# Cutting each pair of mask sums in two, one half behind each attention block

## What was changed

`conv` takes a list of halves. In each pair but the last of a group, the first block's matmuls of the mask sum stand between the two attention blocks and the second block's behind them; the waits for the tile go with the first half. In the last pair of a group of attention, and before the loop, both halves stand together as before.

```diff
-            def conv(c):
+            def conv(c, hs=(0, 1)):
                 g, q = c
                 k = CONV_AT[c]
-                tile_wait(pe, ("conv", k))
-                if g == 0:
-                    pe.wait_ge(xl16_done, q + 1)
+                if hs[0] == 0:
+                    tile_wait(pe, ("conv", k))
+                    if g == 0:
+                        pe.wait_ge(xl16_done, q + 1)
                 acc = attn_ps if g == 0 else conv_ps
-                for h in range(2):
+                for h in hs:
...
+                whole = p % PG == PG - 1
                 attn(2 * p)
+                if not whole:
+                    for c in AFTER[p]:
+                        conv(c, (0,))
                 attn(2 * p + 1)
                 for c in AFTER[p]:
-                    conv(c)
+                    conv(c, (0, 1) if whole else (1,))
```

## The computation

```python
h = maximum(layernorm(x), 0)                 # x: 4096 x 256
type_sum = adj @ h                           # adj: 4096 x 4096, of 0 and 1
attn_a = sigmoid(concat([type_sum, h], 1) @ Wa.T + ba)
attn_b = sigmoid(concat([type_sum, h], 1) @ Wb.T + bb)
hw = h @ W_sa
scores = (hw @ a_left)[:, None] + (hw @ a_right)[None, :]
e = where(adj != 0, exp(-leaky_relu(scores, 0.01)), 0)
x_a = (e / (sum(e, 1) + 1e-5)) @ hw
x_b = adj @ (h @ W_gcnb) + b_gcnb
out = x + sigmoid(attn_a * x_a + attn_b * x_b)
```

## Where the time went without the edit

| | before |
|---|---|
| time, median of 3 runs | 674.5 us (673.79 to 675.12) |
| profiled execution, its own time | 673.97 us |
| its span in the trace | 672.2 us |
| TensorE matmul busy | 642.6 us, 96% |
| VectorE busy | 514.3 us, 77% |
| ScalarE busy | 397.1 us, 59% |
| GpSimd busy | 379.9 us, 57% |
| granted TensorE clock, 100 to 640 us | 1.00 |

### Its profile

How to read it: one execution, slowest core, us unless ns; L and a number is a source line. 1 busy time by engine, 2 the same in 40 slices (tenths; PEclk the granted TensorE clock), 3 DMA queues, 4 the chain that set the end, 5 groups by cost and what they waited for, 6 DMA issues and landing times.

```text
span 672.2 us, 8971 instructions
## 1 busy us (share of the span) xinstructions
PE 642.6 (96%) x2967; PEld 435.1 (65%) x3016; DVE 514.3 (77%) x926; ACT 397.1 (59%) x603; POOL 379.9 (57%) x204
## 2 busy tenths in 40 slices
PE   4599899999999999999999999999999999999996
PEld 2144477667676676666667677667666676666785
DVE  3976799767787687858867599797976787566695
ACT  5576658465664645637556476573854565654663
POOL 5555455545465445654466456865485547545494
PEclk9699899999999999999999999999999999999999
DMA  8698965776677766956587555975688667776340
GB/s 331 212 338 307 367 221 191 258 225 215 192 257 266 225 193 221 331 199 201 206 271 276 171 176 187 330 250 187 192 274 274 215 191 238 247 246 193 122 157 32
DMA packets 45982, 154.35 MB, mean 230 GB/s; under 512 B 6256, under 2 KB 6896, under 8 KB 45936
## 3 DMA queue, kind: packets, MB, share of 16 engines
q1 hardware_dynamic: 22464, 79.70, 35.4%
q10 hardware_dynamic: 23472, 74.09, 32.9%
HBM read 149.56 MB, written 4.21 MB: 229 GB/s over the span
## 4 chain that ended last, share of the span: by engine, by line
PE 93%; DMA 3%; DVE 2%; issue 1%; POOL 1%; ACT 1%; ACTq 0%; DVEq 0%
PE attn_ps L792 17%; PE attn_ps L793 17%; PE attn_ps L794 17%; PE conv_ps L776 16%; PE conv_ps L775 14%; PE post_ps L818 2%; PE post_ps L820 2%; PE post_ps L819 2%; PE attn_ps L775 1%; DMA xin<-in_x 1%; PE attn_ps L776 1%; DMA raw<-in_adjt 1%; PE post_ps L862 1%; DMA wst<-in_wsat 1%; DVE junk L584 1%
## 5 line engine op out<-in xcount | busy, mean ns | idle before, releaser
L364 POOL TENSOR_TENSOR esum<-esum,g_all 128x1024 f32<-128x1024 f32 x120 | 295.1, 2459 | 241.5 <-DVE g_lo L624 240.2
L624 DVE TENSOR_TENSOR g_lo<-g_all,g_hi 128x1024 fp32r<-128x1024 f32 x128 | 196.7, 1536 | 81.1 <-ACT g_hi L447 80.6
L447 ACT ACTIVATE g_hi<-g_all 128x1024 fp32r<-128x1024 f32 x128 | 135.2, 1056 | 186.6 <-PE attn_ps L794 174.5
L792 PE MATMUL attn_ps<-g_hi,x_hi 128*128 128x512 f32 x508 | 209.0, 411 | 1.5 <-DVE s_lo L632 1.5
L793 PE MATMUL attn_ps<-g_hi,x_lo 128*128 128x512 f32 x508 | 198.6, 391 | 0.0
L794 PE MATMUL attn_ps<-g_lo,x_hi 128*128 128x512 f32 x508 | 198.4, 390 | 0.0
L617 DVE SCALAR_TENSOR_TENSOR g_all<-e_ps,cap,raw 128x512 f32<-128x512 f32 x256 | 178.9, 739 | 17.8 <-ACT e_ps L440 12.8
L440 ACT ACTIVATE e_ps<-lbc,nr 128x512 f32<-128x512 f32 x256 | 166.0, 678 | 21.3 <-DVE g_all L617 12.6
L776 PE MATMUL conv_ps<-raw,xl 128*128 128x512 bf16 x448 | 174.3, 389 | 3.5
L775 PE MATMUL conv_ps<-raw,xh 128*128 128x512 bf16 x403 | 157.7, 391 | 2.6 <-DMA raw<-in_adjt 2.6
L792 PEld LDWEIGHTS attn_ps<-g_hi,x_hi 128*128 128x128 f32 x508 | 95.4, 188 | 25.1 <-issue 1.9
(11 more groups left out here) (84 smaller groups left out, 474.7 us busy)
## 6 DMA issues: line engine op xcount, KB each, us to landing
raw<-in_adjt SPq DMA_DIRECT2D x128, 512.0 KB, 4.6
raw<-in_adjt ACTq DMA_DIRECT2D x128, 512.0 KB, 3.6
xres<-in_x SPq DMA_DIRECT2D x8, 512.0 KB, 6.5
xin<-in_x ACTq DMA_DIRECT2D x14, 256.0 KB, 6.0
xg<-in_x SPq DMA_DIRECT2D x7, 512.0 KB, 6.8
out<-xres SPq DMA_DIRECT2D x7, 512.0 KB, 3.9
lbc<-l_scratch ACTq DMA_DIRECT2D x8, 256.0 KB, 5.5
wraw<-in_weights ACTq DMA_DIRECT2D x1, 514.0 KB, 6.9
```

The source lines that it names most:

```text
L364: pool.tensor_tensor(s, s, src, ALU.add).then_inc(esum_done, 1)
L447: act.activation(g_hi[:, p % RH, :, :], g_all[:, p % RG, :, :], ACT.Copy).then_inc(ghi_done, 1)
L624: dve.tensor_tensor(g_lo[:, p % RH, :, :], g_all[:, p % RG, :, :], g_hi[:, p % RH, :, :].bitcast(F32), ALU.subtract).then_inc(glo_done, 1)
L792: pe.matmul(attn_ps[:, f, :], x_hi[:, j, cols], hi, start=(j == 0), stop=False)
```

## Timing with the edit

Change in run time: +0.59%.

The changed kernel takes 677.9 us (median of 9 runs, 675.76 to 679.02) and the kernel before, measured beside it, 673.79 us (9 runs): ratio 1.0059, 95% interval 1.0042 to 1.0075. It is about 4.1 us slower. The span of the profiled execution grew from 672.2 to 676.1 us.

What follows compares the result with a forecast made beforehand. The prediction took TensorE to bound the kernel, with no matmul added or removed; 92 cuts at 0 to 0.02 us gave 0 to 1.8 us, estimated at 0.7 us, and nothing else reaching the end: 675.2 us, from 673.6 to 677.2 us.

Steps and rivals of the forecast that it cites:

- TensorE bounds the loop, and no wait is there to be won: Main loop: 512-column matmuls follow without a gap, so almost no wait that another order could take away.
- Its two waits that the prediction named: TensorE over the whole span: 1.5 us for s_lo and 2.6 us for an adjacency tile, once each.
- the price of a cut: 92 cut mask pairs: one more entry and return each, 0 to 0.02 us; 0 to 1.8 us in all, estimated 0.7.
- The 0.229 us that the prediction took as the plain pace: Main loop: eleven matmul steps from 335.21 to 337.73 us take 2.52 us, 0.229 us each.
- The lower end of its range, nothing: Entry to the mask sum: no cost per cut if the extra belongs to the tile's wait, absent in the second half.
- where the margin is tightest: First pair of a group two blocks after the last: s_lo done at 277.2 us, mask sum near 279.4, some 2 us left.
- the later release of g_hi and g_lo: Second attention block ends 0.9 us later, delaying their freeing; three buffers take that up, nothing reaches the end.
- The other side: Full 0.02 us per cut, earlier half waiting some tenths in several groups: 677.0 us; chance of slower by over 0.2% 0.37.

## Review

### Why the prediction was wrong

The forecast was 675.2 us, no measurable change, in a range up to 677.2 us. The kernel takes 677.9 us against 673.79 us before: ratio 1.0059 (1.0042 to 1.0075), slower.

**The cause.** Each cut makes TensorE go once more from the 32-bit matmuls of the attention sum to the 16-bit matmuls of the mask sum and back, and such a round trip costs about 0.034 us: 3.1 us over 91 of the 92 cut pairs in the trace, of the 3.3 us that the loop of the 128 attention pairs lost. The profiled execution took 3.9 us longer in all; its other 0.6 us lies ahead of the loop, in code that did not change, and that start varied by 2.3 us over the eight profiled executions. With 16-bit mask matmuls the cut raised an ordinary pair (20 matmuls, no output rows behind it) from 4.567 to 4.606 us, and in a second pair of kernels, where the mask sum streamed a constant, from 4.568 to 4.605 us. With 32-bit mask matmuls over the same constant it left the pair at 4.54 us (4.539 uncut, 4.538 cut); there the uncut pair, too, is 0.029 us shorter than with 16-bit ones, as its one round trip is gone. With four pieces instead of two the pair took 4.661 us and the kernel 683.76 us. The evidence on the kind is the pace of the pairs, one trace for each kernel: the medians of the whole kernels over the constant rose by 2.5 us with 16-bit and by 2.1 us with 32-bit mask matmuls, and of the latter only 0.8 us is found in the loop, in single pairs.

**Right: TensorE bounds the loop, and no wait is there to be won.** Its two waits that the prediction named, 1.5 us for s_lo (the low part of a finished group's sum, made by VectorE) and 2.6 us for an adjacency tile, are 1.5 and 2.9 us after the change, and the granted clock stayed at 1.00, its level of 2.4 GHz, from 90 to 640 us in both.

**Wrong: the price of a cut.** The prediction put it at 0 to 0.02 us and took 0.7 us for 92 cuts. It compared one step at an entry (0.24 us) with the one behind it (0.22 us); the step before that one, the return to the attention sum and the steps behind the return it put at nothing. The mean steps over 83 half pairs (6 attention and 4 mask matmuls each) of the trace after show the rest. The step from the last attention matmul into the mask sum is 0.235 us and the next 0.238 us, where steps inside the mask sum are 0.226 us and those of a long run of attention matmuls, from the twelfth on, 0.227 us: 0.020 us too long. The return, read over two steps, takes 0.457 us instead of 0.453 us, and the three steps behind it are 0.232, 0.230 and 0.232 us, 0.013 us too long together. That sums to 0.037 us, where an ordinary cut pair took 0.039 us more. The 0.229 us that the prediction took as the plain pace, from eleven steps up to the mask sum's first matmul, already held a part of this price. The lower end of its range, nothing, rested on the idea that the long step belongs to the wait for the tile; the second half has no such wait, and the two steps of its entry are as long (0.236 and 0.238 us).

**What the trace shows of the mechanism.** Within one kind of operand each weight load runs a step ahead of its matmul. The first 16-bit load behind a 32-bit matmul does not: it starts with 0.27 us idle before it, when its matmul is due, and 195 loads do so after the change instead of 103. The Trainium skill, in "TensorE: Matmul & The Clock Gate", section "Step-by-step: what each phase is for", says that TensorE pulls weight loads ahead of matmuls in flight, when the row groups don't conflict or the load goes to the background weight buffer. The trace agrees within one kind of operand, and at the entries to the 16-bit matmuls it shows the load not pulled ahead. That the late load is itself what lengthens the steps was not isolated, nor whether the weights' kind, the moving operand's kind or its stride matters (the 16-bit operand takes every second 16-bit element, the 32-bit one all of its elements), since they changed together; shown is that the price comes and goes with the kind.

**Wrong in place, small in size: where the margin is tightest.** The prediction picked the first mask pair of g = 4 and saw some 2 us left. It had 1.3 us and no wait. The tight place was the first mask pair of g = 6: there s_hi (the high part of the finished group's mask sum, made by ScalarE) waits for the last matmuls of the output rows that still read the old one, s_lo follows it, and the earlier mask half waited for s_lo. It cost 0.33 us.

**Right: the later release of g_hi and g_lo (the two parts of the attention weights) is taken up.** Pairs without a mask sum took 0.02 us more in total, and no wait for g_lo stands in TensorE's list. Among the weight loads one stands, 0.3 us in the last pair, behind the loop; from the start of that pair to the end both traces take 12.0 us. The slack is finite: with the whole mask pair between the two attention blocks, which ends the second block by 8 matmuls later instead of 4, single pairs waited for s_lo and g_lo, the loop grew by 2.4 us and the kernel took 678.12 us, while ordinary pairs kept their 4.57 us. So an equal time there has another cause, and some 1.7 us of it, beyond what its trace shows in the loop, is not explained.

**The other side.** The prediction's sentence for a slower outcome (the full 0.02 us for each cut, and waits of the earlier half for s_lo) named the two terms that occurred. It mis-sized the first, by some 0.014 us in each of 92 pairs, and expected the second in several groups, where it occurred in one.

### What to carry to other kernels

Where TensorE is the bound and streams without gaps, keep matmuls of one operand kind together: here each change between 32-bit and 16-bit matmuls and back cost 0.03 to 0.04 us, small for one and 3 us for 92. Price a border over all the steps around it, against the pace of a long unbroken run, and not against the one step beside it. When a reordering gives the same time as another, look at the pace of an ordinary pair and at the single pairs with waits separately; the two losses here looked alike in the total and differed in both.

### What was not expected of the hardware

The kind of operand at a border decides whether the next weight load runs ahead, with 0.27 us of idle weight load at each entry and a border price of about 0.034 us. The kernel with 32-bit mask matmuls in the loop, and so no border of kinds there, took 670.78 us in the uncut order, 0.9947 of the time before (0.9927 to 0.9967), although its weight loads take 188 ns instead of 96 ns and its steps are no shorter: they are hidden behind matmuls of 0.23 us. It multiplies a constant stretch of h's low part in place of the adjacency, so it leaves out the mask sums of seven groups and is a measurement, not a faster kernel.
